# Feature product, tangent-space map and log scatter of a graph network: three phases against one, in seven batches of 56 columns

**Profile.** How to read it: one execution, slowest core, us unless ns; L and a number is a source line. 1 busy time by engine, 2 the same in 40 slices (tenths; PEclk the granted TensorE clock), 3 DMA queues, 4 the chain that set the end, 5 groups by cost and what they waited for, 6 DMA issues and landing times. The chain is left out here.

```text
span 6981.5 us, 71007 instructions
## 1 busy us (share of the span) xinstructions
PE 4358.8 (62%) x15481; PEld 2549.3 (37%) x15481; DVE 5126.6 (73%) x10981; ACT 2624.1 (38%) x5003; POOL 3856.1 (55%) x3240
## 2 busy tenths in 40 slices
PE   0145000033332333338999999799999996999996
PEld 0034000022221222224555555455555553544443
DVE  5878533598994777766777777589999995777775
ACT  2245222255552444442222222223333333444443
POOL 0000677788873777645434343065656553677776
PEclk9578555556665666668999999899999998999998
DMA  4255999466663545534444444344444443666663
GB/s 80 69 143 166 219 257 255 132 199 201 197 195 103 194 170 192 183 130 143 135 137 139 134 139 135 101 134 139 138 138 139 135 140 112 194 182 178 182 182 113
DMA packets 827132, 1091.10 MB, mean 156 GB/s; under 512 B 115297, under 2 KB 625956, under 8 KB 825466
## 3 DMA queue, kind: packets, MB, share of 16 engines
q1 hardware_dynamic: 528722, 594.12, 28.9%
q10 hardware_dynamic: 201936, 280.62, 12.4%
q0 software_dynamic: 96208, 213.87, 11.1%
HBM read 705.84 MB, written 382.48 MB: 156 GB/s over the span
## 5 line engine op out<-in xcount | busy, mean ns | idle before, releaser
L2441 PE MATMUL r_pm<-r_hm,r_w 128*128 128x448 f32 x3584 | 1369.5, 540 | 1.8 <-DVE r_at L2637 1.8
L2396 POOL DMA_INDIRECT r_r<-hr,r_idx x784 | 1011.6, 1290 | 305.3 <-issue 214.0
L2591 DVE SCALAR_TENSOR_TENSOR r_hm<-r_types,r_ht 128x896 f32<-128x896 f32 x896 | 1040.2, 1197 | 138.8 <-PE r_pm L2441 101.0
L1656 PE MATMUL y_pt<-ident,y_xn 128*128 128x128 f32 x784 | 180.2, 422 | 1361.3 <-ACT y_xn L1694 1009.9
L2441 PEld LDWEIGHTS r_pm<-r_hm,r_w 128*128 128x128 f32 x3584 | 674.2, 191 | 629.5 <-issue 615.5
L1656 PEld LDWEIGHTS y_pt<-ident,y_xn 128*128 128x128 f32 x784 | 159.5, 226 | 1374.8 <-ACT y_xn L1694 1017.1
L1591 POOL DMA_INDIRECT y_r<-own,y_idx x392 | 504.0, 1286 | 113.4 <-issue 112.6
L1591 POOL DMA_INDIRECT y_r<-t,y_idx x392 | 473.4, 1208 | 116.4 <-issue 116.4
L2784 POOL DMA_INDIRECT out<-f_xn,f_odx x392 | 416.3, 1062 | 127.4 <-issue 118.1
L2776 POOL DMA_INDIRECT f_r<-x,f_idx x392 | 393.8, 1004 | 143.4 <-issue 118.3
L1364 POOL DMA_INDIRECT own0s<-l_r,l_idx x392 | 396.3, 1011 | 111.8 <-issue 90.8
(11 more groups left out here) (537 smaller groups left out, 10520.8 us busy)
## 6 DMA issues: line engine op xcount, KB each, us to landing
r_lines<-lin SPq DMA_DIRECT2D x112, 896.0 KB, 6.3
f_lines<-lin SPq DMA_DIRECT2D x56, 1344.0 KB
states<-y_r SPq DMA_DIRECT2D x56, 952.0 KB, 6.9
x<-y_xn ACTq DMA_DIRECT2D x56, 896.0 KB, 3.9
r_types<-lin SPq DMA_DIRECT2D x112, 448.0 KB, 4.1
mx<-p_mx ACTq DMA_DIRECT2D x98, 274.0 KB, 2.5
l_mx<-mx SPq DMA_DIRECT2D x98, 274.0 KB, 9.3
y_se<-own0s SPq DMA_DIRECT2D x28, 959.0 KB, 6.2
```

Source lines behind the costliest of these rows:

```text
L1656: last = nc.tensor.transpose(tile_of(pt, q), xn[u % 2][:, q, :], g.ident[:, :])
L2396: pool.indirect_dma_start(out=r[u % 4][:, q, :], out_offset=None, in_=g.hr[n], in_offset=bass.IndirectOffsetOnAxis(ap=idx[u % 4][:, q:q + ...
L2441: last = mm(pm[:, a, 0:HALF], w[:, k, :], hm[:, k, a * HALF:(a + 1) * HALF], start=(k == 0), stop=(k == TYPES - 1))
L2591: nc.vector.scalar_tensor_tensor(hm[:, k, :], types[u % 2][:, 0, :], float(k), ht[u % 2][:, :], ALU.is_equal, ALU.mult).then_inc(masked, 1)
```

**Old kernel.**

| what | value |
|---|---|
| median of the runs before | 6992.99 us |
| the profiled execution: its time, its span | 6983.27 us, 6981.5 us |
| first load of x in the product phase | starts at 417.38 us |
| last operation of the product phase | VectorE, at 652.09 us, 0.68 us long |
| chain of the map phase | from the table load at 654.86 us to beta at 723.81 us |
| last scatter of the log phase | starts at 1254.24 us |
| first load of the next phase | starts at 1261.53 us |

**Reference program.**

```python
def _L0_gnn_ref(x, W, lin_bias, att, conv_bias, edge_src, edge_dst):
    h = proj(mobius_matvec(W, x, C), C)        # mx = x @ W.T; norms of x and mx; artanh, tanh
    hyp_bias = proj(expmap0(lin_bias, C), C)
    h = proj(mobius_add(h, hyp_bias, C), C)
    log_x = logmap0(h, C)                      # artanh of the norm again
    ...                                        # attention over the edges, a sum per target node
```

**Change tried.** The three phases become one, `phase_embed`, which treats the 392 columns as seven batches of 56 columns (14 chunks). A batch lives in one of two SBUF tiles `r` with whole output rows: x is loaded once into the tail of the row, and the product is copied from PSUM into its head, where alpha and beta are applied in place; `mx` no longer goes to HBM and back, and x is no longer loaded a second time. In step s the map, mixing and scatter of batch s-1 run beside the product of batch s. The map chain is run seven times, on 56 columns each. The copies of the product out of PSUM go from VectorE to ScalarE. The scatter reads its row numbers straight from `place_i`, and all loops are written out.

```diff
 FACW = HEADS * (KC + 2) + 1
+BATCHES = 7
...
-def phase_product(g):
-def phase_map(g):
-def phase_log(g):
+def phase_embed(g):
+    S = KE // BATCHES
+    CH = S // Q
+    assert S * BATCHES == KE and CH * Q == S and BATCHES * CH == NCHUNK
+    LAST = BATCHES - 1
+            return ctx.enter_context(nc.sbuf_tensor("q_" + name, shape, dt))
+        r = [sb(f"r{b}", [P, S, OWN0 + D]) for b in range(2)]
+        xt = [sb(f"xt{b}", [P, CHUNK]) for b in range(2)]
+        x2 = [sb(f"x2{b}", [P, Q, D]) for b in range(4)]
+        m2 = [sb(f"m2{b}", [P, Q, D]) for b in range(4)]
+        by = [sb(f"by{b}", [P, Q, ROW0]) for b in range(2)]
+        sxx, smm, sxy, alpha, beta = [[sb(f"{n}{b}", [P, S]) for b in range(2)]
+                                      for n in ("sxx", "smm", "sxy", "alpha", "beta")]
+        t = [sb(f"t{n}", [P, S]) for n in range(14)]
+        pt = [ctx.enter_context(nc.psum_tensor(f"q_pt{b}", [P, 512], F32)) for b in range(2)]
+        pm = [ctx.enter_context(nc.psum_tensor(f"q_pm{b}", [P, 2, 512], F32)) for b in range(2)]
+        xl = [g.sem(f"q_xl{j}") for j in range(CH)]
+        put = [g.indirect_sem(f"q_put{j}") for j in range(CH)]
+        stored = [g.sem(f"q_stored{j}") for j in range(CH)]
...
+        out = g.own0.rearrange("(p c q) d -> c p q d", p=P, q=Q)
+        def nth_chunk(b, j):
+            return b * CH + j + 1
+        def cols(j):
+            return slice(j * Q, (j + 1) * Q)
         with nc.Block() as block:
             @block.sync
             def _(sp):
+                def load(b, j):
+                    if b > 0:
+                        sp.wait_ge(turned, nth_chunk(b - 1, j))
+                    if b > 1:
+                        sp.wait_ge(put[j], 16 * Q * (b - 1))
+                        sp.wait_ge(stored[j], 16 * (b - 1))
+                    sp.dma_start(r[b % 2][:, cols(j), OWN0:OWN0 + D], rows(g.ins["x"], b * CH + j)).then_inc(xl[j], 16)
+                for j in range(CH):
+                    load(0, j)
+                for s in range(BATCHES + 1):
+                    for j in range(CH + 3):
+                        if s > 0 and j < CH:
+                            sp.wait_ge(mixed, nth_chunk(s - 1, j))
+                            sp.dma_start(out[(s - 1) * CH + j], r[(s - 1) % 2][:, cols(j), 0:TROW + 1]
+                                         ).then_inc(stored[j], 16)
+                        if s < LAST and j >= 3:
+                            load(s + 1, j - 3)
+                for j in range(CH):
+                    sp.wait_ge(stored[j], 16 * BATCHES)
             @block.gpsimd
             def _(pool):
+                for b in range(BATCHES):
+                    for j in range(CH):
+                        if b > 0:
+                            pool.wait_ge(put[j], 16 * Q * b)
+                        pool.wait_ge(mixed, nth_chunk(b, j))
+                        for q in range(j * Q, (j + 1) * Q):
+                            pool.indirect_dma_start(
+                                out=g.own0s, out_offset=bass.IndirectOffsetOnAxis(
+                                    ap=g.place_i[:, b * S + q:b * S + q + 1], axis=0),
+                                in_=r[b % 2][:, q, :], in_offset=None, bounds_check=NPAD - 1,
+                                oob_is_err=False).then_inc(put[j], 16)
+                for j in range(CH):
+                    pool.wait_ge(put[j], 16 * Q * BATCHES)
             @block.tensor
             def _(pe):
+                for n in range(NCHUNK + 1):
+                    b, j = divmod(n, CH)
+                    if n < NCHUNK:
+                        pe.wait_ge(xl[j], 16 * (b + 1))
+                        if n > 1:
+                            pe.wait_ge(copied, n - 1)
+                        for q in range(Q):
+                            last = nc.tensor.transpose(pt[n % 2][:, q * P:(q + 1) * P],
+                                                       r[b % 2][:, j * Q + q, OWN0:OWN0 + D], g.ident[:, :])
+                        last.then_inc(turned, 1)
+                    if n > 0:
+                        m = n - 1
+                        pe.wait_ge(copied, m + 1)
+                        if m > 1:
+                            pe.wait_ge(moved, m - 1)
+                        for q in range(Q):
+                            o = (q % 2) * (ROW0 + 1)
+                            last = nc.tensor.matmul(pm[m % 2][:, q // 2, o:o + ROW0 + 1], xt[m % 2][:, q * P:(q + 1) * P],
+                                                    g.w0aug[:, :], start=True, stop=True)
+                        last.then_inc(product, 1)
             @block.scalar
             def _(act):
+                def turn_in(n):
+                    act.wait_ge(turned, n + 1)
+                    if n > 1:
+                        act.wait_ge(product, n - 1)
+                    nc.scalar.copy(xt[n % 2][:, :], pt[n % 2][:, :]).then_inc(copied, 1)
+                def take(n):
+                    b, j = divmod(n, CH)
+                    act.wait_ge(product, n + 1)
+                    if b > 1:
+                        act.wait_ge(put[j], 16 * Q * (b - 1))
+                        act.wait_ge(stored[j], 16 * (b - 1))
+                        act.wait_ge(factors, b - 1)
+                    view = pm[n % 2][:, :, 0:2 * (ROW0 + 1)].rearrange("p a (s c) -> p a s c", s=2)
+                    rb = r[b % 2][:, cols(j), :]
+                    nc.scalar.copy(sxy[b % 2][:, cols(j)].rearrange("p (a s) -> p a s", s=2), view[:, :, :, ROW0])
+                    nc.scalar.copy(rb[:, :, 0:ROW0].rearrange("p (a s) c -> p a s c", s=2),
+                                   view[:, :, :, 0:ROW0]).then_inc(moved, 1)
+                    if n > 3:
+                        act.wait_ge(summed, n - 3)
+                    nc.scalar.activation(x2[n % 4][:, :, :], rb[:, :, OWN0:OWN0 + D], ACT.Square)
+                    act.wait_ge(moved, n + 1)
+                    nc.scalar.activation(m2[n % 4][:, :, :], rb[:, :, 0:D], ACT.Square).then_inc(squared, 1)
+                def embed(s, j):
+                    if s < BATCHES and j < CH:
+                        turn_in(s * CH + j)
+                    if s < BATCHES and 0 < j <= CH:
+                        take(s * CH + j - 1)
+                for s in range(BATCHES + 1):
+                    if s == 0:
+                        for j in range(CH + 1):
+                            embed(s, j)
+                        continue
+                    b = s - 1
+                    act.wait_ge(asked, 2 * b + 1)
+                    nc.scalar.activation(t[0][:, :], t[6][:, :], ACT.Sqrt)
+                    nc.scalar.activation(t[1][:, :], t[7][:, :], ACT.Sqrt).then_inc(rooted, 1)
+                    embed(s, 0)
+                    act.wait_ge(log_asked, 2 * b + 1)
+                    nc.scalar.activation(t[4][:, :], t[3][:, :], ACT.Ln).then_inc(logged, 1)
+                    embed(s, 1)
+                    act.wait_ge(tanh_asked, b + 1)
+                    nc.scalar.activation(t[5][:, :], t[5][:, :], ACT.Tanh).then_inc(tanhed, 1)
+                    embed(s, 2)
+                    act.wait_ge(asked, 2 * b + 2)
+                    nc.scalar.activation(t[2][:, :], t[11][:, :], ACT.Sqrt).then_inc(rooted, 1)
+                    embed(s, 3)
+                    act.wait_ge(log_asked, 2 * b + 2)
+                    nc.scalar.activation(t[4][:, :], t[3][:, :], ACT.Ln).then_inc(logged, 1)
+                    act.wait_ge(factors, b + 1)
+                    for j in range(CH):
+                        n = b * CH + j
+                        if n > 1:
+                            act.wait_ge(mixed, n - 1)
+                        for q in range(Q):
+                            last = nc.scalar.activation(by[n % 2][:, q, :], g.yrow[:, :], ACT.Copy,
+                                                        scale=beta[b % 2][:, j * Q + q:j * Q + q + 1])
+                        last.then_inc(scaled, 1)
+                        embed(s, j + 4)
             @block.vector
...
+                def sums(s, j):
+                    if s < BATCHES and j < CH:
+                        n = s * CH + j
+                        v.wait_ge(squared, n + 1)
+                        own.mark(nc.vector.tensor_reduce(sxx[s % 2][:, cols(j)], x2[n % 4][:, :, :], AX_X, ALU.add))
+                        own.mark(nc.vector.tensor_reduce(smm[s % 2][:, cols(j)], m2[n % 4][:, :, :], AX_X, ALU.add))
+                        own.wait()
+                        v.sem_inc(summed, 1)
...
+                def map_factors(k, s):
+                    ask(t[6], sxx[k % 2], MIN_NORM ** 2, ALU.max)
+                    ask(t[7], smm[k % 2], MIN_NORM ** 2, ALU.max)
+                    v.sem_inc(asked, 1)
+                    v.wait_ge(rooted, 2 * k + 1)
+                    newton(xn, t[6], t[10])
+                    newton(mn, t[7], t[10])
...
+                    v.sem_inc(tanh_asked, 1)
+                    sums(s, 0)
+                    v.wait_ge(tanhed, k + 1)
...
```

(193 more changed lines are left out.)

45 lines of the change are left out of this document (2 added, 43 removed).

**Predicted.** Each step was taken as map plus ScalarE-paced mixing, somewhat above GpSimd's 72 us. 45 us, six steps of 83 us and a last of 103 us gave 646 us in place of 838, so 6812 us, range 6745 to 6880.

**After the run.** New time over old: 0.9647, so faster.

The changed kernel takes 6743.72 us (6740.6 to 6744.69, 4 runs) where the kernel before takes 6992.95 us: a ratio of 0.9647, with a 95% interval of 0.9636 to 0.9658, or 249 us less. The range of the prediction began at 6745 us, so the time lies 1.3 us outside it, on the fast side; that is less than the interval of the ratio leaves open, which spans 6738 to 6754 us. The profiled execution after took 6743.37 us, its span is 6741.6 us, 239.9 us less than the span before; the remaining 9 us of the 249 are there because the profiled execution of before was 10 us faster than the median of its kernel.

What follows compares the result with a forecast made beforehand.

Steps and rivals of the forecast that it cites:

- The change can't remove the scatters; it hides product and map behind them.: Scatters on GpSimd: about 1.28 us each, 72 us for a batch of 56, with product and map hidden behind them.
- the small deduction that I made for contention between busier engines: Merged stage: a little taken off the gain of about 190 us because busier engines contend.
- A step of 83 us, above GpSimd's 72: Each of six overlapped steps: map about 31 us, then mixing 14 chunks on ScalarE about 52 us; GpSimd needs 72.
- 45 us for the product of the first batch: Start of the merged stage: the first batch's product runs alone, 14 chunks at about 3 us each.
- A last step of about 103 us: End of the merged stage: a map, then 14 chunks of scatters, about 103 us.
- The HBM traffic falls, and DMA at a share of 1.06 is relieved.: DMA engines: the change lowers HBM traffic and relieves them; no size was given.
- The forecast of 646 us for the stage: Merged product, map and scatter stage: 646 us in place of 838 us, a gain of about 190 us.
- The strongest way to the other side: Merged stage: VectorE slows scatters, waits make steps about 110 us, kernel ends at about 7000 us; chance of slower 0.02.

**Why the prediction had the direction right, and one engine and the size wrong.**

**What made the kernel faster.** Product and map of a batch now run in the shadow of the scatters of the batch before it. The three phases took 844.2 us one behind the other and take 626.5 us as one. That the overlap is the cause was shown by taking it away with all else left as changed: with the product of the next batch begun only after all scatters of the last, the kernel took 7119.3 us against 6743.7, slower than the 6993 us before the change. Neither the leaner GpSimd loop nor the dropped traffic makes the gain on its own: even without the 114 us that this run pays for seven maps in place of one (an estimate, from 26 us a map there and 69 us before) it would be no faster than the kernel before, and a scatter took 1.011 us before and 1.006 after.

**"The change can't remove the scatters; it hides product and map behind them."** Right. GpSimd's pace of 1.28 us a scatter didn't change, though VectorE beside it went from 39% to 87% busy (200.54 of 519 us, 409.71 of 470 us). So the small deduction that I made for contention between busier engines was wrong. The recorded time of ScalarE's square of x grew from 633 to 705 ns, but not its pace: two squares behind each other started 0.54 us apart before and 0.53 us apart after.

**A step of 83 us, above GpSimd's 72: a map of 31 us, then mixing at 4 us a chunk on ScalarE, 52 us.** That map and mixing follow each other and outlast the scatters was right; the engine that paces the mixing was wrong. The map takes 30.6 us. The mixing takes 48.3 us, and VectorE paces it, at 3.55 us a chunk, and busy for 9.0 to 9.2 of 10 us: with the mixing itself, the bias, and for about 1.3 us with the two sums of a chunk of the next batch, for which the prediction had no price. ScalarE needs 3.28 us a chunk and waits for VectorE at the end. That 52 lies near 48.3 is in part luck, as it is also not 14 times 4, which is 56. The measured period is 78.5 us, so six steps are 27 us shorter than forecast: the largest term of the miss. That GpSimd doesn't set the step is shown by its standstill of 4.8 to 6.0 us at the start of a step's mixing, and by taking the product out from between the mixing: the step grew by 10.7 us and the kernel by 66.8 us.

**45 us for the product of the first batch.** It took 37.4 us, from 413.7 us to the start of the first map at 451.1 us, 8 us less: a chunk took 2.7 us and not 3.

**A last step of about 103 us.** From the start of the last map at 922.9 us to the end of the last scatter at 1028.5 us it took 105.6 us. The 11.6 us from there to the first load of the next phase, at 1040.2 us, were not in the sum; before, the same gap was 6.3 us. The forecast of 646 us for the stage thus met 626.5 us.

**"The HBM traffic falls, and DMA at a share of 1.06 is relieved."** This was a side remark without a term in the sum, and before the first run I expected it to be worth under 15 us. That step failed: three to five tenths of the gain hang on it. The old phases moved about 184 MB in 844 us, the new one moves about 106 MB in 615 us, at a share of 0.66 (0.69 in the overlapped steps). With the same traffic put back beside the merged stage the kernel took 6875.4 us, and 6818.0 us with transfers that didn't hold up the queue; both times the DMA engines stood at a share of 1.06 to 1.07 and 269 to 272 GB/s, and x came late to TensorE. So five to seven tenths of the gain would be left with the phases merged and the traffic kept: 249 less 132 us, or less 74 us.

**Phases whose code didn't change.** The sum took them as fixed. In the two traces they are 22 us shorter (3.7 us ahead of the stage, 18.5 us behind it), of which 13.6 us lie in the second attention layer with what follows it up to the recurrent phase (954.5 us before, 940.9 after). The other kernels with seven batches had 940.5 to 943.3 us there, those with fourteen 959.1 and 959.7. It goes with the program rather than with the single execution; its cause stays open, and no run was made on it.

**The strongest way to the other side**, scatters slowed by VectorE and waits that pile up to 110 us a step, didn't happen. Waits of ScalarE for TensorE did pile up with fourteen batches of 28 columns, 137 us in 13 waits, and the kernel took 6997.0 us.

Summed up, I forecast 6812 us, a gain of 181 us, and 249 were measured. Of the 68 us, 20 are the stage that came out shorter (646 against 626.5 us), 11 the deduction for contention with the rounding of 192 to 190, 22 the unchanged phases, 6 the stage before, which my 838 us had taken too short (844.2 us), and 9 the profiled execution of before, which ran 10 us under its median. The time lies 1.3 us below the low end of the range, which was laid around the sum of one stage; 31 of the 68 us (22 and 9) lie outside that stage.

**What to carry to other kernels.**

When phases with different bounding engines stand one behind the other, merging them in batches hides the cheaper ones, and the new period is found by adding, for each engine that works in order, all that one step gives it, the other batch's work included (here on VectorE a map of 30.6 us plus 48.3 us of mixing with the sums of the next batch), and not from the engine that was the bound before. Add up the bytes of the phases over the new, shorter time before merging: traffic that was harmless in sequence (a share of 0.70 and 1.06 in turn) fills the DMA engines once it is overlapped; here the merge paid in full only with the intermediates kept in SBUF. When a chain of small operations is repeated per batch, larger batches are cheaper (seven took 6744 us, fourteen 6983 to 6997 us), and a batch has to be at least long enough that the first load of the next batch is there before an in-order engine comes to it.

**What I had not expected of the hardware.**

- With the traffic put back the DMA engines of the core moved 269 to 272 GB/s in the overlapped stage at a share of 1.06 to 1.07, and 252 GB/s in the scatter phase before at 1.06. A landing of x took a median of 3.9 us in the changed kernel and 11.0 to 11.6 us with the traffic put back, while the issue of a scatter on GpSimd stayed at 1.00 us.
- A scatter's cost on GpSimd was the same beside a VectorE busy for 39% and for 87% of the time: 1.011 and 1.006 us.
- The map operation on 28 columns took 0.19 us, on 56 columns 0.22 us, on 392 columns 0.57 us: halving a small operation saves about a seventh of it.
- The recorded time of an operation on ScalarE is not its pace. A square of 128x512 took 633 ns in the product phase before, 705 ns in the merged stage, and 795 ns with one batch at a time, where no mixing or scatter ran beside it. The next square starts 0.54 us later in the first and 0.53 us later in the second:

```profile
560.03 0.63 ACT L1148 ACTIVATE p_x<-p_x 128x512 f32<-128x512 f32 x1
560.57 0.62 ACT L1150 ACTIVATE p_m<-p_mx 128x512 f32<-128x512 f32 x1
...
659.99 0.71 ACT L1207 ACTIVATE q_x<-q_r 128x512 f32<-128x512 f32 x1
660.52 0.70 ACT L1209 ACTIVATE q_m<-q_r 128x512 f32<-128x512 f32 x1
```
